# A bidirectional scan over 8 by 8 windows: bank uses and transfers in another order, C's first half in a buffer per direction, diagonals in rows of 8 KB

## Chip, cores, metric

One NeuronCore of a Trainium2 chip runs the whole program in one launch. The metric is device time of the program in microseconds (us), median of the runs. The engines are named as in the profile: PE (TensorE), DVE (VectorE), ACT (ScalarE), POOL (GpSimd), SP (SyncE, which here only issues DMAs).

## The reference

Input x is 32 x 96 x 56 x 56 floats. Layer 0 is a depthwise 7 x 7 convolution, a layer norm over channels, an MLP of 384 with GELU, and the addition of x. Layer 1 normalises each image, takes the silu, cuts it into 8 x 8 windows (49 an image, 64 time steps each) and runs a selective scan over each window in four directions: by rows, by columns, and both backwards. All in 32-bit floats:

```python
xz = xh @ in_proj_w;  xc, z = jnp.split(xz, 2, axis=-1)          # 96 -> 2 x 192
xc = silu(conv3x3_depthwise(xc) + conv_b)
xs = [x0, x1, x0 reversed, x1 reversed]                          # K = 4 directions, L = 64
x_dbl = einsum('bkdl,kcd->bkcl', xs, x_proj_w)                   # 6 rows dt, 16 rows B, 16 rows C
delta = softplus(dts @ dt_w + dt_b);  A = -exp(A_logs)
h = h * exp(delta * A) + (delta * u) * B                         # each step, 192 channels x 16 states
y = sum over states of h * C;  y = sum of the four directions + D * xs
out = x + alpha * (silu_in + (layer_norm(y) * silu(z)) @ out_proj_w)
```

## The kernel before, in words

`layer0` runs first and leaves its results in DRAM (act_d, base_d). `layer1`, where the whole change lies, works through 196 tiles of 8 windows, 512 pixels each. A body of the loop over tiles has 48 steps (STEPS1): 24 for the direction pair f = 0 (rows and rows backwards) and 24 for f = 1 (columns). Within such a phase the steps run over 6 groups J of 32 channels and the halves h = 0 (forward) and h = 1 (backward), two steps each (s = 0, 1, four windows each); PHASE_J and PHASE_H say which. The 128 partitions of state hold 32 channels times four groups of states.

At each step p the engines do:
- PE: `inputs` for step p + 1 (L1096), 32 matmul instructions that multiply the turned delta * u (du_t) with a matrix of B's values (dg) into one of two PSUM tiles dbu; it waits until scan p - 1 is done. Each second step `sum_states` (L1114) sums the states of the unit six steps back (LAG). Then `front`: the pieces of the next tile's input work and of the last tile's output, each at a step of its own.
- ACT: `decays` for step p + 4 (AHEAD), exp(delta * A) into one of six slots of state; and the pieces that belong to the step.
- DVE: the scan (L1542) over dbu and state, in place.
- POOL: each second step the product of state with C (L1021, `times_c`).

Everything that isn't scan shares one PSUM bank, pp. The list PP gives the order of its uses in a body (with the tile they work for, +1 the next, -1 the last): each use waits until the one ahead of it has been read. The tables S_... name the step of each piece: S_CEN the centring of the next tile's xa (PE), S_NORM its normalisation (DVE, writes xc), S_CONV the convolution in two parts, S_XD the product x_dbl, S_Z the gate's two products z0 and z1, S_ZSILU the silu of the gate (ACT), S_YOUT the output product (PE), S_OUT the output addition (DVE, into xa), S_BT the picking of B's rows, S_YE the copies out of yb.

Delta is made six times a tile, once per f and third j of the channels (CHAINS: step, f, j; names d00 to d12 are their later transposes). Such a chain starts at its step with a matmul into sp_p (PE, L1187); ACT then does Abs, Relu and Exp in that step, Square and Ln one step later (L_SQUARE, L_LOG), and the last Exp, the power, two steps later (L_POWER, L1398). DVE multiplies L_TIMES steps after the start (L1546) and adds L_STEP steps after it (L1555), which gives dd. POOL multiplies dd by u L_U steps after the start (`times_u`, L1035 for f = 0, L1037 for f = 1, which reads u turned). PE transposes the product through pp (L1193) at the steps in DUT, and ACT copies it to du_t.

SP issues all transfers of layer 1 in one order written out in `body`: `steps_out` (dd to DRAM, dlx) and `both_halves` (dlx back to dl, four of 256 KB, over all partitions); `c_out` (C's rows to DRAM, cd) and `c_rows` (cd to cc, four of 256 KB, L892); `b_rows_out` (B's rows b_s to DRAM, dgx) and `diagonals` (dgx to dg, L913); `shift_rows` for the convolution; `load_act` and `load_base` into xa, and `store` from xa. xa serves as input tile and as output tile, so `load_act` waits for the stores. dg holds, in each of 128 rows (time), B's 16 values in columns of their own and zeros elsewhere; it is made by writing b_s into a zeroed DRAM array with one pitch and reading it back with a shorter one.

## Time and profile before

| | us |
|---|---|
| median of 3 runs (33336.26 to 33353.55) | 33336.7 |
| profiled execution, its own time | 33388.57 |
| its span, first to last instruction | 33386.7 |
| PE matmul busy (81%) | 27060.0 |
| DVE busy (77%) | 25712.6 |
| ACT busy (74%) | 24598.6 |
| POOL busy (70%) | 23438.5 |

The first tenth of the span is layer 0, in which POOL is idle; after it all four engines stay at seven to eight tenths in every slice, which shows a loop of equal tiles. The mean granted clock of TensorE is 0.905 of full speed, and the DMA engines are about half busy. Busy shares of this kind are read together with the waits: an engine's idle time counts only where the next one waits for it.

### The profile page before, as it was taken

To read this page: it belongs to the slowest core of one execution; us is meant where nothing else is said; L and a number is where in the kernel's file an instruction comes from. 1 tells how busy PE (TensorE), PEld (TensorE's weight loads), DVE (VectorE), ACT (ScalarE), POOL (GpSimd) and SP (SyncE) were. 2 spreads that over 40 slices of the span, in tenths; PEclk is the share of its full clock that TensorE was granted. 3 is DMA by queue.
4 is the path that set the end of the run, shared out by engine and by line. 5 is a ranking of instruction groups with operands and counts; after the bars stand their busy time and mean duration, and the time that the engine had idled before them with its cause. 6 is when DMAs were issued, how large, how long until landed. Compare 5 with 4: busy or idle time off the path is not lost.

```text
span 33386.7 us, 960940 instructions
## 1 busy us (share of the span) xinstructions
PE 27060.0 (81%) x392014; PEld 10115.3 (30%) x392014; DVE 25712.6 (77%) x17727; ACT 24598.6 (74%) x38218; POOL 23438.5 (70%) x6232
## 2 busy tenths in 40 slices
PE   9998878788887878778787777888787877878787
PEld 2332333333333333323233333333332333333232
DVE  7886777777777777777777777777777777777777
ACT  4554777777777777777777777777777777777777
POOL 0000777777777777777777777777777777777777
PEclk9998889998898988898898888889898898889889
DMA  3333555555555555555555555555555555555554
GB/s 84 91 88 78 108 105 110 104 108 105 107 107 107 108 105 107 104 107 107 106 108 105 108 104 108 106 107 106 107 108 104 109 104 107 106 106 107 106 109 97
DMA packets 5791314, 3476.98 MB, mean 104 GB/s; under 512 B 3903361, under 2 KB 5107713, under 8 KB 5766337
## 3 DMA queue, kind: packets, MB, share of 16 engines
q1 hardware_dynamic: 5779408, 3345.25, 50.1%
q8 instruction: 3286, 53.84, 0.7%
q0 software_dynamic: 8560, 77.41, 0.7%
q14 instruction: 60, 0.48, 0.0%
HBM read 2736.75 MB, written 472.59 MB: 96 GB/s over the span
## 4 chain that ended last, share of the span: by engine, by line
PE 37%; ACT 20%; SPq 10%; issue 8%; DVE 7%; DMA 7%; POOL 0%; ACTq 0%; DVEq 0%; POOLq 0%
PE dbu L1096 15%; PE yb L1114 7%; DVE state L1542 6%; ACT state L1314 6%; SPq L913 4%; DMA xa<-act_d 3%; SPq L839 3%; DMA dlx<-dd 3%; PE sp_p L1187 3%; PE pp L1160 3%; SPq L870 2%; PE pp L1193 2%; ACT xd L1367 2%; ACT sp_a L1383 2%; ACT sp_y L1386 1%
## 5 line engine op out<-in xcount | busy, mean ns | idle before, releaser
L1021 POOL TENSOR_TENSOR state<-state,cc 128x2048 f32<-128x2048 f32 x4704 | 21334.8, 4546 | 6680.5 <-DVE state L1542 5712.0
L1542 DVE TENSOR_TENSOR_SCAN state<-state,dbu 128x1024 f32<-128x1024 f32 x9408 | 21049.1, 2273 | 3149.5 <-PE dbu L1096 3115.5
L1096 PE MATMUL dbu<-dg,du_t 64*32 64x256 f32 x301056 | 11240.0, 411 | 2777.6 <-DVE state L1542 2631.3
L1314 ACT ACTIVATE state<-dl,a_neg 128x512 f32<-128x512 f32 x18816 | 12267.2, 711 | 1580.6 <-PE yb L1119 984.7
L1096 PEld LDWEIGHTS dbu<-dg,du_t 64*32 64x32 f32 x301056 | 5152.4, 112 | 10038.7 <-issue 9097.7
L1114 PE MATMUL yb<-state,mask 128*32 128x512 f32 x37632 | 5691.9, 680 | 6.2 <-POOL state L1021 5.2
L1546 DVE SCALAR_TENSOR_TENSOR sp_p<-sp_p,sp_y 128x512 f32<-128x512 f32 x1176 | 822.9, 700 | 3508.7 <-ACT sp_p L1398 3508.7
L1193 PE MATMUL pp<-ident,dd 128*128 128x128 f32 x4704 | 932.3, 330 | 2055.3 <-DVE xa L1576 1385.3
L233 POOL DMA_DIRECT2D act_d<-acted x32 | 16.2, 507 | 3069.7 <-DVE mixed L504 2781.2
L449 DVE SCALAR_TENSOR_TENSOR acc<-image,cw_v,acc 96x432 f32<-96x432 f32 (+2 forms) x2912 | 1687.4, 647 | 0.0
L266 PE MATMUL conv_p<-shifted,cw 128*32 128x424 f32 (+3 forms) x12096 | 1608.3, 531 | 0.4 <-DVE b1g L418 0.4
L1383 ACT ACTIVATE sp_a<-sp_p 128x512 f32<-128x512 f32 x1176 | 703.0, 598 | 1186.4 <-PE sp_p L1187 1181.7
L1114 PEld LDWEIGHTS yb<-state,mask 128*32 128x32 f32 x37632 | 783.2, 114 | 2358.6 <-issue 2067.2
L1187 PE MATMUL sp_p<-xd,dt_l 128*128 128x512 f32 x2352 | 1418.5, 688 | 3.0 <-DVE dd L1555 1.6
L1193 PEld LDWEIGHTS pp<-ident,dd 128*128 128x128 f32 x4704 | 592.1, 162 | 2581.1 <-DVE xa L1576 1478.6
L1406 ACT ACTIVATE du_t<-pp 128x512 f32<-128x512 f32 x1176 | 686.1, 583 | 725.7 <-PE pp L1193 725.7
L1416 ACT ACTIVATE ye<-yb 128x512 f32<-128x512 f32 x1176 | 687.5, 585 | 494.7 <-PE yb L1114 494.7
L1160 PE MATMUL pp<-xs,cw 96*32 96x448 f32 (+1 forms) x7056 | 1006.1, 562 | 13.3 <-DMA xs<-ye 9.7
L1037 POOL TENSOR_TENSOR dd<-dd,u 128x512 f32<-128x512 f32 x588 | 904.2, 1538 | 0.0
L1141 PE MATMUL pp<-xa,center 96*96 96x512 f32 x392 | 344.2, 975 | 667.3 <-DMA xa<-act_d 667.3
L1422 ACT ACTIVATE yf<-pp 128x512 f32<-128x512 f32 (+1 forms) x392 | 233.0, 595 | 884.8 <-PE pp L1202 877.5
L1390 ACT ACTIVATE sp_a<-sp_y,log_bias 128x512 f32<-128x512 f32 x1176 | 849.7, 723 | 31.8
(169 smaller groups left out, 24359.9 us busy)
## 6 DMA issues: line engine op xcount, KB each, us to landing
dl<-dlx SPq DMA_DIRECT2D x4704, 256.0 KB, 4.7
cc<-cd SPq DMA_DIRECT2D x3136, 256.0 KB, 6.0
dg<-dgx SPq DMA_DIRECT2D x6272, 64.0 KB, 3.4
dlx<-dd SPq DMA_DIRECT2D x1176, 252.0 KB, 3.5
shifted<-in_x SPq DMA_DIRECT2D x384, 392.0 KB, 12.6
xs<-ye SPq DMA_DIRECT2D x1176, 112.0 KB, 3.3
xs<-ye SPq DMA_DIRECT2D x588, 128.0 KB, 3.2
image<-in_x SPq DMA_DIRECT2D x32, 1176.0 KB, 24.3
```

The costliest lines, as they stand in the source:

```text
L266: last = nc.tensor.matmul(dst[:, :, lo:hi], cw[:, cb * PCOLS + w, :], src.rearrange("p (i j) -> p i j", j=W)[:, :, lo + e:hi + e], start=t ...
L449: nc.vector.scalar_tensor_tensor(dst, src, weight, dst, ALU.mult, ALU.add).then_inc(tap_done, 1)
L913: sp.dma_start(dg[DIAG_ROWS * q:DIAG_ROWS * q + DIAG_ROWS, h, :, col:col + wide], lines[:, :, 0:wide]).then_inc(dg_in[h], 16)
L1021: nc.gpsimd.tensor_tensor(its, its, cc[:, h, :, :].rearrange("p s x -> p (s x)"), ALU.mult).then_inc(hc_done, 1)
L1096: last = nc.tensor.matmul(dst.rearrange("p m t -> p t m"), du_t[its, j, col:col + JC], by_time[:, :, MG * g:MG * g + MG], start=True, stop ...
L1114: last = nc.tensor.matmul(bank[JC * m:JC * m + JC, :].rearrange("p (k q t) -> p k q t", k=2, t=WPX), mask[:], src[:, ::-1, ::-1, ::-1] if ...
L1160: last = nc.tensor.matmul(windows(pp[32 * q:32 * q + 32, :])[:, :, :, a:c], cw[:, 3 * cb + d, :], windows(xs[:, 2 * (cb % 3) + cb // 3, :] ...
L1187: nc.tensor.matmul(sp_p[:], dt_l[:, f, j, :], xd[:, f, :], start=True, stop=True).then_inc(sp_due, 1)
L1193: last = nc.tensor.transpose(pp[:, 128 * blk:128 * blk + 128], block_of(dd[:, 1, :], blk), ident[:])
L1314: nc.scalar.activation(state[:, slot, :, m * WPX:m * WPX + WPX].rearrange("p (q k) t -> p q k t", k=2), by_place(dl[:, J // 2, 2 * h + J % ...
L1383: nc.scalar.activation(sp_a[:], sp_p[:], ACT.Abs)
L1542: nc.vector.tensor_tensor_scan(its, its, dbu[p % 2][:], 0.0, ALU.mult, ALU.add).then_inc(scan_done, 1)
```

## The change

Three kinds of edits, all in `layer1`:
1. The tables. A chain's multiplication on DVE comes four steps after its start instead of three, in the same step as the sum; POOL's product with u comes five steps after instead of four. Two chains start at 3 and 44 instead of 6 and 43. The centring of xa is at step 2 instead of 4, the output product at 42 instead of 39, the output addition at 43 instead of 41, the silu of z at 42 instead of 38, B's rows for f = 0 at 38 instead of 35; transposes, convolution part 1, silu, mean and copies move by one or two steps. PP follows.
2. Transfers. `c_out` writes plain window order in two transfers instead of four for each f, and POOL's product reads state as two halves of four windows. cc has three buffers: one for h = 0 of each f, and one shared for h = 1. `diagonals` issues four transfers of 32 rows by 8 KB for each half (16 and 1 KB pieces in eight transfers before), and the DRAM array of B has a pitch of 8 KB and 64 bytes; dg is laid out as two blocks of 32 steps, so the moving side of the dbu matmul and its destination are read and written in two parts.
3. The order in which SP issues all this.

```diff
-S_CEN, S_VAR, S_NORM = 4, 7, 9
+S_CEN, S_VAR, S_NORM = 2, 7, 9
...
-L_SQUARE, L_LOG, L_POWER, L_TIMES, L_STEP, L_U = 1, 1, 2, 3, 4, 4
-S_ZSILU = 38
...
+L_SQUARE, L_LOG, L_POWER, L_TIMES, L_STEP, L_U = 1, 1, 2, 4, 4, 5
+S_ZSILU = 42
...
-DIAG_ROWS = 16
-DIAG_PITCH = 512
-DIAG_PAD = 256
...
+DIAG_ROWS = 32
+DIAG_WIDE = 4 * DIAG_ROWS * NS
+DIAG_PITCH = DIAG_WIDE + NS
...
-        dg = sb("dg", [128, 2, 4, TQ * NS])
+        dg = sb("dg", [128, 2, TQ // DIAG_ROWS, DIAG_WIDE])
...
-        cc = sb("cc", [128, 2, 2, STEP])
+        cc = sb("cc", [128, 3, TW, MG * WPX])
...
-        dgx = nc.dram_tensor("dgx", (8, 129 * DIAG_PITCH), F32, kind="Internal").ap()
+        dgx = nc.dram_tensor("dgx", (2, 128 * DIAG_PITCH), F32, kind="Internal").ap()
...
+
+        def slot_of_c(f, h):
+
+            return 2 if h else f
...
-                        for k in range(2):
-                            sp.dma_start(cd[f, h].rearrange("s (v k) g m t -> k (g m) (s v) t", k=2)[k],
-                                         halves(xd[top:top + NS, f, :])[:, k, :].rearrange("n (q t) -> n q t", t=WPX)
-                                         ).then_inc(cd_in[f], 16)
+                        sp.dma_start(cd[f, h].rearrange("w g m t -> (g m) w t"),
+                                     xd[top:top + NS, f, :].rearrange("n (w t) -> n w t", t=WPX)).then_inc(cd_in[f], 16)
...
                     phase = T * 2 + f
+                    before = phase - (1 if h else 2)
+                    copied = T * CDS + CDS
+                    multiplied = before * UPP + (LAST_STEP[h] // 2 + 1)
                     if h == 0:
-                        sp.wait_ge(cd_in[f], T * CDS + CDS)
-                    if later(phase):
-                        sp.wait_ge(hc_done, phase * UPP + (LAST_STEP[h] // 2 + 1 - UPP))
+                        sp.wait_ge(cd_in[f], copied)
+
+                    summed = (f, h) == (1, 0) and not isinstance(T, int)
+                    if not summed and not (isinstance(before, int) and before < 0):
+                        sp.wait_ge(hc_done, multiplied)
                     for g in range(NG):
-                        src = cd[f, h].rearrange("s w g m t -> g (s w) (m t)")[g]
-                        sp.dma_start(cc[JC * g:JC * g + JC, h, :, :].rearrange("p s (w x) -> p (s w) x", w=WPS),
-                                     src.unsqueeze(0).broadcast_to([JC, TW, MG * WPX])).then_inc(cc_in[h], 16)
+                        src = cd[f, h].rearrange("w g m t -> g w (m t)")[g]
+                        sp.dma_start(cc[JC * g:JC * g + JC, slot_of_c(f, h), :, :], src.unsqueeze(0).broadcast_to([JC, TW, MG * WPX])).then_inc(cc_in[h], 16)
...
-                    spots = dgx[:, DIAG_PAD:DIAG_PAD + 128 * DIAG_PITCH].rearrange("k (p x) -> p k x", x=DIAG_PITCH)
-                    sp.dma_start(spots[:, :, 0:NS], b_s[:]).then_inc(dg_out, 16)
+                    for h in range(2):
+                        rows = dgx[h].rearrange("(p x) -> p x", x=DIAG_PITCH)[:, 0:DIAG_WIDE]
+                        sp.dma_start(rows.rearrange("p (k x) -> p k x", k=4)[:, :, 0:NS],
+                                     b_s[:, 4 * h:4 * h + 4, :]).then_inc(dg_out, 16)
...
-                    sp.wait_ge(dg_out, phase * 16 + 16)
-                    wide = DIAG_ROWS * NS
+                    sp.wait_ge(dg_out, phase * 32 + 32)
                     for q in range(128 // DIAG_ROWS):
-                        first = DIAG_PAD + q * DIAG_ROWS * DIAG_PITCH
-                        lines = dgx[4 * h:4 * h + 4, first:first + DIAG_ROWS * (DIAG_PITCH - NS)].rearrange(
-                            "k (r x) -> r k x", x=DIAG_PITCH - NS)
-                        col = q * DIAG_ROWS % TQ * NS
-                        sp.dma_start(dg[DIAG_ROWS * q:DIAG_ROWS * q + DIAG_ROWS, h, :, col:col + wide],
-                                     lines[:, :, 0:wide]).then_inc(dg_in[h], 16)
+                        lines = bass.AP(dgx.tensor, (128 * h + DIAG_ROWS * q) * DIAG_PITCH,
+                                        [[DIAG_WIDE, DIAG_ROWS], [1, DIAG_WIDE]])
+                        sp.dma_start(dg[DIAG_ROWS * q:DIAG_ROWS * q + DIAG_ROWS, h, q % (TQ // DIAG_ROWS), :],
+                                     lines).then_inc(dg_in[h], 16)
...
                     if has(b):
+                        c_rows(b, 1, 0)
                         b_rows_out(b, 1)
                         steps_out(b, 1, 0)
                         both_halves(b, 1, 0)
                     if has(b + 1):
                         shift_rows(b)
                     if has(b):
+                        diagonals(b, 1, 0)
                         steps_out(b, 1, 1)
                         both_halves(b, 1, 1)
-                        diagonals(b, 1, 0)
-                        c_rows(b, 1, 0)
                         steps_out(b, 1, 2)
                         diagonals(b, 1, 1)
                         both_halves(b, 1, 2)
                         c_rows(b, 1, 1)
                     if has(b + 1):
                         c_out(b, 0)
+                        c_rows(b + 1, 0, 0)
+                        steps_out(b + 1, 0, 0)
+                        both_halves(b + 1, 0, 0)
                         c_out(b, 1)
                         b_rows_out(b + 1, 0)
-                        steps_out(b + 1, 0, 0)
-                        both_halves(b + 1, 0, 0)
                         steps_out(b + 1, 0, 1)
+                        diagonals(b + 1, 0, 0)
                         both_halves(b + 1, 0, 1)
                     if has(b - 1):
                         store(b, 0)
-                    if has(b + 1):
-                        diagonals(b + 1, 0, 0)
-                        c_rows(b + 1, 0, 0)
-                    if has(b - 1):
                         store(b, 1)
                     if has(b + 1):
                         diagonals(b + 1, 0, 1)
-                        steps_out(b + 1, 0, 2)
-                        both_halves(b + 1, 0, 2)
                     if has(b + 2):
                         if has(b - 1):
                             sp.wait_ge(stored, b * STORES)
                         else:
                             sp.wait_ge(pp_ready, uses_before(b, "cen") + 1)
                         load_act(b + 2)
+                    if has(b + 1):
+                        steps_out(b + 1, 0, 2)
+                        both_halves(b + 1, 0, 2)
...
-                    its = state[:, slot, :, :].rearrange("p w x -> p (w x)")
-                    nc.gpsimd.tensor_tensor(its, its, cc[:, h, :, :].rearrange("p s x -> p (s x)"),
+                    its = state[:, slot, :, :].rearrange("p (q k) x -> p k q x", k=2)
+                    nc.gpsimd.tensor_tensor(its, its, cc[:, slot_of_c(f, h), :, :].rearrange("p (k q) x -> p k q x", k=2),
                                             ALU.mult).then_inc(hc_done, 1)
...
-                                by_time = dg[its, h, 2 * k + s, :].rearrange("p (t n) -> p t n", n=NS)
-                                last = nc.tensor.matmul(dst.rearrange("p m t -> p t m"), du_t[its, j, col:col + JC],
-                                                        by_time[:, :, MG * g:MG * g + MG], start=True, stop=True)
+                                block = slice((2 * k + s) * DIAG_ROWS * NS, (2 * k + s + 1) * DIAG_ROWS * NS)
+                                by_time = dg[its, h, :, block].rearrange("p q (t n) -> p q t n", n=NS)
+                                last = nc.tensor.matmul(dst.rearrange("p m (q t) -> p q t m", t=DIAG_ROWS),
+                                                        du_t[its, j, col:col + JC],
+                                                        by_time[:, :, :, MG * g:MG * g + MG], start=True, stop=True)
```

The order of instructions at three places. First DVE at steps 40 and 41 of a tile in the loop, the fifth chain (d01) and the output; "state" rows are scans, sp_p the chain's multiplication, dd its sum, xa the output addition. Before:

```order
L1545 REGISTER_ALU
L1546 SCALAR_TENSOR_TENSOR sp_p<-sp_p,sp_y 128x512 [waits sp_act_1]
L1539 ISA
L1540 ISA [waits da_done_1]
L1542 SCALAR_TENSOR_TENSOR state<-state,dbu0 128x1024 [waits dbu_ready_1]
L1553 REGISTER_ALU [waits sp_mul_1]
L1555 TENSOR_TENSOR dd<-sp_p,sp_r 128x512 [waits hd_done_1,dl_out]
L1574 REGISTER_ALU
L1575 REGISTER_ALU [waits pp_ready]
L1576 SCALAR_TENSOR_TENSOR xa<-pp,alp,xa 96x512 [waits base_in_1]
L1540 ISA
L1542 SCALAR_TENSOR_TENSOR state<-state,dbu1 128x1024 [waits dbu_ready_1]
```

The same engine and chain in the changed kernel:

```order
L1549 REGISTER_ALU
L1550 SCALAR_TENSOR_TENSOR sp_p<-sp_p,sp_y 128x512 [waits sp_act_1]
L1557 REGISTER_ALU [waits sp_mul_1]
L1559 TENSOR_TENSOR dd<-sp_p,sp_r 128x512 [waits hd_done_1,dl_out]
L1544 ISA
L1546 SCALAR_TENSOR_TENSOR state<-state,dbu1 128x1024 [waits dbu_ready_1]
L1543 ISA
L1544 ISA [waits da_done_1]
L1546 SCALAR_TENSOR_TENSOR state<-state,dbu0 128x1024 [waits dbu_ready_1]
L1578 REGISTER_ALU
L1579 REGISTER_ALU [waits pp_ready]
L1580 SCALAR_TENSOR_TENSOR xa<-pp,alp,xa 96x512 [waits base_in_1]
```

The multiplication has moved behind a scan and stands directly ahead of the sum, and the output addition stands two scans further on.

Second ACT, the same chain: L1394 is its logarithm (L1398 after the change) and L1398 its power (L1402), z the silu of the gate. Before:

```order
L1314 ACTIVATE state<-dl,a_neg 128x8x64 [waits ysum_done_1]
L1314 ACTIVATE state<-dl,a_neg 128x8x64
L1394 ACTIVATE sp_a<-sp_a,log_bias 128x512 [waits sp_sq_1]
L1353 ISA
L1356 ACT_TABLE_LOAD [waits g_done_1]
L1356 ACTIVATE z<-zi 128x1024 [waits pp_read]
L1510 ACT_TABLE_LOAD
L1398 ACTIVATE sp_p<-sp_a,log_bias 128x512 [waits sp_ln_1]
L1314 ACTIVATE state<-dl,a_neg 128x8x64 x2
```

In the changed kernel, from the logarithm on:

```order
L1398 ACTIVATE sp_a<-sp_a,log_bias 128x512 [waits sp_sq_1]
L1402 ACTIVATE sp_p<-sp_a,log_bias 128x512 [waits sp_ln_1]
L1318 ACTIVATE state<-dl,a_neg 128x8x64 x2
L1420 ACTIVATE ye1<-yb1 128x512 [waits ysum_done_1]
L1315 REGISTER_ALU
L1318 ACTIVATE state<-dl,a_neg 128x8x64 [waits ysum_done_1]
L1318 ACTIVATE state<-dl,a_neg 128x8x64 x3
L1315 REGISTER_ALU
L1318 ACTIVATE state<-dl,a_neg 128x8x64 [waits ysum_done_1]
L1318 ACTIVATE state<-dl,a_neg 128x8x64
L1357 ISA
L1360 ACT_TABLE_LOAD [waits g_done_1]
```

The silu of z with its two table loads has moved out from between logarithm and power and stands behind the decays of later steps.

Third SP at the end of the loop's body, from the last store of the output on; xa<-act_d is the load of the next input tile. Before:

```order
L913 DMA dg<-dgx 16x4x256 [waits dg_out,dbu_ready_1]
L913 DMA dg<-dgx 16x4x256 x7
L860 REGISTER_ALU
L861 DMA dlx<-dd 1024x1x63 [waits dl_done_1]
L868 ISA [waits da_done_1]
L870 DMA dl<-dlx 32x4x512 [waits dl_out]
L870 DMA dl<-dlx 32x4x512 x3
L957 REGISTER_ALU
L812 ISA [waits stored_1]
L812 DMA xa<-act_d 96x512
```

In the changed kernel:

```order
L916 DMA dg<-dgx 32x2048 [waits dg_out,dbu_ready_1]
L916 DMA dg<-dgx 32x2048 x3
L956 REGISTER_ALU
L814 ISA [waits stored_1]
L814 DMA xa<-act_d 96x512
L862 REGISTER_ALU
L863 DMA dlx<-dd 1024x1x63 [waits dl_done_1]
L870 ISA [waits da_done_1]
L872 DMA dl<-dlx 32x4x512 [waits dl_out]
L872 DMA dl<-dlx 32x4x512 x3
```

The load of xa now stands ahead of the last chain's transfers instead of behind them, and the diagonals ahead of it are four transfers instead of eight.

## Rows read from the trace of the kernel before

**Rows 1.** Windows, one stretch: us, busy and count by engine, PEclk, DMA share, GB/s
```profile
14000.00:15600.00 1600.00, 1265.14 (x19878) 480.65 (x19878) 1221.70 (x685) 1211.16 (x1909) 1238.71 (x323) 0.90 0.53 107
```

**Rows 2.** The page's costliest groups: busy, mean ns, idle before and who ended it
```profile
L1021 POOL TENSOR_TENSOR state<-state,cc 128x2048 f32<-128x2048 f32 x4704 | 21334.8, 4546 | 6680.5 <-DVE state L1542 5712.0
...
L1542 DVE TENSOR_TENSOR_SCAN state<-state,dbu 128x1024 f32<-128x1024 f32 x9408 | 21049.1, 2273 | 3149.5 <-PE dbu L1096 3115.5
...
L1096 PE MATMUL dbu<-dg,du_t 64*32 64x256 f32 x301056 | 11240.0, 411 | 2777.6 <-DVE state L1542 2631.3
```

**Rows 3.** Waits over the whole span: us in total, times, longest us
```profile
DVE sp_p L1546 <- ACT sp_p L1398: 3508.7, 1176, 45.1
...
DVE state L1542 <- PE dbu L1096: 3115.5, 2340, 8.6
...
PE dbu L1096 <- DVE state L1542: 2631.3, 1911, 5.7
...
PE pp L1193 <- DVE xa L1576: 1385.3, 194, 7.1
...
POOL state L1021 <- DMA cc<-cd: 960.6, 191, 7.6
...
PE pp L1141 <- DMA xa<-act_d: 667.3, 195, 13.0
...
PE pp L1193 <- DVE xc L1559: 604.8, 195, 3.1
```

**Rows 4.** Timeline of DVE, one tile: start us, us, instruction, idle before it
```profile
15612.07 0.70 DVE L1546 SCALAR_TENSOR_TENSOR sp_p<-sp_p,sp_y 128x512 f32<-128x512 f32 x1 [2.46 <-ACT sp_p L1398]
15612.68 0.67 DVE L1559 TENSOR_TENSOR xc<-xc,pp 96x512 f32<-96x512 f32 x1
...
15631.01 0.70 DVE L1546 SCALAR_TENSOR_TENSOR sp_p<-sp_p,sp_y 128x512 f32<-128x512 f32 x1 [1.71 <-ACT sp_p L1398]
...
15648.48 0.70 DVE L1546 SCALAR_TENSOR_TENSOR sp_p<-sp_p,sp_y 128x512 f32<-128x512 f32 x1 [2.05 <-ACT sp_p L1398]
...
15651.87 11.26 DVE L1542 TENSOR_TENSOR_SCAN state<-state,dbu 128x1024 f32<-128x1024 f32 x5
...
15693.26 0.70 DVE L1546 SCALAR_TENSOR_TENSOR sp_p<-sp_p,sp_y 128x512 f32<-128x512 f32 x1 [3.89 <-ACT sp_p L1398]
...
15710.68 0.70 DVE L1546 SCALAR_TENSOR_TENSOR sp_p<-sp_p,sp_y 128x512 f32<-128x512 f32 x1 [5.18 <-ACT sp_p L1398]
...
15730.78 0.70 DVE L1546 SCALAR_TENSOR_TENSOR sp_p<-sp_p,sp_y 128x512 f32<-128x512 f32 x1 [2.59 <-ACT sp_p L1398]
...
15766.99 0.68 DVE L1559 TENSOR_TENSOR xc<-xc,pp 96x512 f32<-96x512 f32 x1
```

**Rows 5.** Timeline of ACT in the same tile, around the silu of z
```profile
15706.29 1.28 ACT L1356 ACT_TABLE_LOAD   x1
15707.58 1.06 ACT L1356 ACTIVATE z<-zi 128x1024 f32<-128x1024 f32 x1
15708.66 1.28 ACT L1510 ACT_TABLE_LOAD   x1
```

**Rows 6.** Timeline of PE in the same tile, the second convolution
```profile
15660.99 2.53 PE L1160 MATMUL pp<-xs,cw 96*32 96x512 f32 x12
```

**Rows 7.** SyncE's issues at the tile's end; a crowded stretch (windows); landing of xa
```profile
15735.81 6.20 SPq L913 DMA_DIRECT2D dg<-dgx  x8
...
15748.08 0.34 SPq L812 DMA_DIRECT2D xa<-act_d  x1
...
15652.80:15658.20 5.40, 5.40 (x104) 1.91 (x96) 5.30 (x3) 3.77 (x7) 5.40 (x3) 1.00 1.05 214
...
xa<-act_d SPq DMA_DIRECT2D x196, 192.0 KB, 5.6
```

**Rows 8.** Groups of instructions: POOL's products with u, two directions
```profile
L1037 POOL TENSOR_TENSOR dd<-dd,u 128x512 f32<-128x512 f32 x588 | 904.2, 1538 | 0.0
...
L1035 POOL TENSOR_TENSOR dd<-dd,u 128x512 f32<-128x512 f32 x588 | 752.6, 1280 | 120.1 <-DVE dd L1555 120.1
```

24 lines of the change are left out of this document (11 added, 13 removed).

## Prediction, made before the changed kernel ran

> **What bounds the kernel now.** I read the rates first: in an undisturbed stretch of the second layer PE is busy 1265.14 of 1600 us, POOL 1238.71, DVE 1221.70, ACT 1211.16 [rows 1]. Nobody is full. A tile of 512 pixels takes 154.3 us, from one xc<-xc,pp on DVE to the next (15612.68 to 15766.99) [rows 4], so per tile PE works 122.0, POOL 119.5, DVE 117.8 and ACT 116.8. There are 196 tiles (1176 of the sp_p instructions of DVE, six a tile [rows 3]), 30.2 ms of the 33.4; the first layer isn't touched. A microsecond a tile is 196 us.
>
> Next the groups: the time is in 9408 scans on DVE (48 a tile), the 32 matmuls that fill dbu for each (11240.0 us / 9408 = 1.19 us a step), and 4704 multiplications by C on POOL, 24 a tile [rows 2]. dbu has two buffers: PE may fill step p+1 only when scan p-1 is done. DVE and PE walk in step, and a stop of either becomes one of the other.
>
> Then who waits for whom [rows 3], divided by 196: DVE 17.9 us a tile for ACT's last softplus step (sp_p), 15.9 for dbu. PE stands 13.4 for the scans, 7.1 for the output addition (xa), 3.1 for the normalisation (xc), 3.4 for the load of xa. The first three of PE's, 23.6, are DVE standing: xa and xc stand behind a wait for sp_p in DVE's order. DVE's rows show them [rows 4]: 2.46, 1.71, 2.05, 3.89, 5.18 and 2.59 us, 17.88 in one tile. So what bounds the tile is not an engine but the way sp_p -> ACT -> DVE, six times: PE makes the matmul, ACT needs six functions, and three steps later DVE stops for the result and with it everything. The longest has its cause in ACT's rows: between logarithm and power stand two table loads of 1.28 and z's silu of 1.06, 3.62 us [rows 5].
>
> **The change, part by part.** Steps are the 48 of a tile.
>
> *Softplus (L_TIMES 3 to 4).* Each of the six multiplications on DVE now stands one scan later, directly ahead of its sum. Five scans in a row take 11.26 us [rows 4], 2.25 each; that much more time ACT has. The six waits become 0.21, 0, 0, 1.64, 2.93 and 0.34. The 2.93 goes altogether, since z's silu moves from step 38 to 42, behind the power of that chain (step 39): 3.62 is more than 2.93. What is left is 2.2 us, so 15.7 of 17.9 go. The cost: sum and product are now neighbours on DVE, the second waits for the first to be written. No row has this pair; between nothing and one whole product (0.70 [rows 4]) each; I take 0.2, so 1.2 a tile. The new chain positions (6 to 3, 43 to 44) leave ACT the same four steps.
>
> *How much of 15.7 reaches the end.* At best all, since PE stood through it. But at 154.3 - 15.7 = 138.6 us PE would be busy 88%, and its work is lumpy: a step with the second convolution holds 2.53 us [rows 6] beside 1.19 of dbu, against a scan of 2.25. Only one buffer lies between, so DVE's wait for dbu (15.9) must grow; so far PE caught up while DVE stood. At worst everything is taken over, 0. I take two thirds, 10.5 us, nearer to the upper end, because what stands now is PE as well as DVE in the same moments.
>
> *Bank order, output.* Before, PE turns inputs (d00) at step 40 right behind yout at 39, into the one bank pp, which DVE frees with the output addition at its step 41: 7.1 us [rows 3]. Now yout is at 42, the addition at 43, and z0 uses the bank at 43, after dbu of step 44, which needs scan 42, the same scan as the addition. PE's 1.19 us cover the addition (0.7, as the normalisation's 0.67 [rows 4]), so nothing of the 7.1 remains. It is already in the sum above, since DVE's stop of 5.18 made most of it. New: the addition can wait about 1 us for yout. Normalisation at step 9 has now no softplus wait ahead of it (chain 6 becomes 3): PE's 3.1 falls to scan plus addition less dbu, 2.25 + 0.7 - 1.19 = 1.8: +1.3 us. b0 at 38 instead of 35, conv, silu and mean each a step earlier: 0 to 1, and I take 0.
>
> *xa.* The load of xa waits for the eight stores of the output, and PE centres it at step 2 instead of 4, while the addition comes at 43 instead of 41: 7 steps instead of 11. In exchange the load goes ahead of the last chain's transfers; before it came after them, from 15735.81 (diagonals) to 15748.08, 12.3 us [rows 7]. Saved and lost 4 steps (4 x 3.2 = 12.8) cancel: the 3.4 stays. Ends: 0 and 6.
>
> *Diagonals.* 16 transfers of 256 KB a tile instead of 32 of 64 KB: 4.2 instead of 2.1 MB. At the 214 GB/s of a crowded stretch [rows 7] the extra 2.1 MB are 9.8 us of transfer a tile; DMA is half idle (0.53 [rows 1]), and each half is asked for four steps before it is used, 12 us against 4.9 for 1 MB plus issue. Hidden, 0; if the xa load stood behind the whole of 1 MB, 4.9 more. SP issues 16 fewer of them and 4 fewer for C, and 2 more for B, so it is earlier if anything.
>
> *C.* The first half has a buffer for each direction, so it's loaded early. POOL's waits for it, 4.9 us a tile [rows 3], go; nobody waits for POOL in that place (the sum stands six steps behind), so 0. The price: the product on POOL reads state by a pattern of 2 x 4 x 256 instead of one run of 2048. The nearest rows are the products for the two directions of u [rows 8]: plain 1280 ns, turned 1538. So 4546 lies between 4546 and 4546 x 1.2 = 5462; runs of 256 are far nearer to plain, I take 4546. The dbu matmul's moving pattern is cut in two pieces of 32 steps and the same 4-element runs; no row shows it, 0 to +20% by the same pair; I take 0.
>
> Here the Trainium skill speaks ("GPSIMD Engine Reference", section Performance pitfalls for Q7 kernels): an inner step over 8 bytes costs half as much again. The new pattern's inner step is 4 bytes, so by that rule the price is nothing. The rows for u charge 20% for a 32-byte step, less than the rule; they agree in direction.
>
> For the xa load the skill's "DMA: Bandwidth & Descriptors" (section Queues, rings and completion order) speaks against the change: each DMA engine takes descriptors in ring order, so a load issued right behind 1 MB waits for it. The load lands after 5.6 us [rows 7], and in the trace it is issued right behind the 1 MB of dl, so that wait is already in its time; by the rule the time would be that of the lateness rival below with 4.9 us, by mine 0.
>
> **Sum a tile:** 10.5 + 1.3 - 1.2 = 10.6, rounded 10.5; times 196 = 2058 us. The profiled execution took 33388.6 (span 33386.7): 31331. The median of the shown runs is 51.9 lower: 31279, said as 31300.
>
> **Rivals.**
> 1. *The waits change hands.* PE takes over two thirds of what DVE gives up, or the xa load is late. For: all four engines at 117 to 122 us, one dbu buffer; DVE's wait for dbu of 15.9 is already as large. Against: PE's 23.6 on DVE. A third of 15.7 is 5.2 a tile: 33337 - 1020 = 32300. With the xa load later by 4.9 us instead and all else as forecast: 31300 + 960 = 32260.
> 2. *The strided product costs what the turned one does.* 24 x 5.46 = 131.1, and with its other work (119.5 - 24 x 4.546 = 10.4) POOL has 141.5 a tile. It couldn't be under that; with some 5% of waits 149: 33337 - 5.3 x 196 = 32300.
> 3. *Slower: POOL's product costs more than any row.* 24 products and 10.4 fill 154.3 when one takes 6.0 us; from there each 0.1 us costs 2.4 a tile, 470 us in all. At 6.5 us: 166.4 a tile, 35700. For it: state is the tile that DVE scans at the same time, and the product alone is 71% of the tile. Against: the run is 256 long, and the turned row is only 20% dearer.
> 4. *Better than forecast:* all of 15.7, and 3.4 of xa: 19.1 a tile, 29600. The granted clock, 0.90 here [rows 1], can also rise when PE stops less; I don't count on it.
>
> **Chances.** Forecast 0.62, with its own range 30700 to 31900; rival 1 0.17, rival 2 0.07, rival 3 (and a matmul slower by its pattern, same sign) 0.09, rival 4 0.05. Range 30700 to 32800: it takes in rivals 1 and 2 and leaves out 3 and 4, and a little of each edge. A measurement of this kernel tells 0.2%, 67 us, from no change. Faster 0.88, same 0.03, slower 0.09; the 0.03 is where waits change hands entirely.
>
> **What would show it.** DVE's waits for ACT sp_p about 430 us over all instead of 3508.7; none near 5 us. PE waiting for DVE xa near 0 and for xc about 350. PE's wait for the scans down from 2631.3 to under 1500, DVE's for dbu up from 3115.5, by up to a thousand. POOL's product at 4.5 us, no waits for cc. PE's wait for xa<-act_d near 667. dg<-dgx 3136 times 256 KB, landing in 4 to 6 us. A tile of 144 us. I'd be wrong if POOL's product is at 5.4 or more, if PE's wait for xa<-act_d exceeds 1500, or if DVE's wait for dbu grows by 2000: then the two thirds were too much.

## The result and the profile after

The changed kernel takes 29826.59 us (median of 4 runs, 29776.7 to 29890.3), against 33345.12 of the kernel before in the same measurement: ratio 0.8945, 95% interval 0.8923 to 0.8967. That is 3519 us, 17.95 us for each of 196 tiles. The forecast was 10.5 a tile, 31300 us, with a range from 30700; the time lies below the range. The direction was right, the size was not.

First the page of the changed kernel, part 1 (busy time, share, count), and the groups of its part 5 that answer to [rows 2]:

```profile
PE 26001.3 (87%) x392014; PEld 9954.7 (33%) x392014; DVE 25708.9 (86%) x17727; ACT 24568.4 (83%) x38218; POOL 23413.4 (79%) x6232
...
L1023 POOL TENSOR_TENSOR state<-state,cc 128x2048 f32<-128x2048 f32 x4704 | 21327.7, 4555 | 2214.6 <-DVE state L1546 1353.6
...
L1546 DVE TENSOR_TENSOR_SCAN state<-state,dbu 128x1024 f32<-128x1024 f32 x9408 | 20932.5, 2269 | 2322.1 <-PE dbu L1099 2314.4
...
L1099 PE MATMUL dbu<-dg,du_t 64*32 64x256 f32 x301056 | 10795.6, 393 | 2560.9 <-DVE state L1546 2035.5
```

DVE, ACT and POOL work as long as before (25708.9 against 25712.6 for DVE); they only stand less. POOL's product over two halves of state takes 4555 ns, against 4546. PE is the exception: with the same 392014 instructions its busy time fell from 27060.0 to 26001.3, and the matmul into dbu from 411 to 393 ns. The mean granted clock rose from 0.905 to 0.964. That answers a part of the question before any experiment: PE's busy time is 1059 us less, and it fell with a higher clock. How much of that reached the end is another question, because PE isn't busy all the time.

The waits of the changed kernel over its span (total, times, longest), the counterparts of [rows 3]:

```profile
DVE state L1546 <- PE dbu L1099: 2314.4, 2234, 11.7
...
PE dbu L1099 <- DVE state L1546: 2035.5, 2233, 2.3
...
POOL state L1023 <- DMA cc<-cd: 857.7, 185, 8.2
...
PE pp L1197 <- DVE xc L1563: 256.3, 188, 1.6
...
DVE xa L1580 <- PE pp L1227: 244.4, 196, 7.9
...
PE pp L1145 <- DMA xa<-act_d: 237.1, 140, 13.0
...
DVE dd L1559 <- DVE sp_p L1550: 226.6, 1147, 0.2
...
DVE sp_p L1550 <- ACT sp_p L1402: 144.9, 197, 45.5
```

DVE's wait for ACT's power fell from 3508.7 to 144.9. The wait of PE for the output addition (1385.3) is not in the list any more. But DVE's wait for dbu, which the forecast let grow by up to a thousand, fell from 3115.5 to 2314.4, and PE's wait for the load of xa from 667.3 to 237.1. POOL's wait for C, which was to go with the third buffer, is still there: 857.7, against 960.6. In one tile the timeline of DVE shows the new order, the pair at the fifth chain and the output addition behind two scans (start, us, idle before):

```profile
15697.48 0.67 DVE L1550 SCALAR_TENSOR_TENSOR sp_p<-sp_p,sp_y 128x512 f32<-128x512 f32 x1
...
15698.35 0.69 DVE L1559 TENSOR_TENSOR dd<-sp_p,sp_r 128x512 f32<-128x512 f32 x1 [0.20 <-DVE sp_p L1550]
...
15704.51 0.75 DVE L1580 SCALAR_TENSOR_TENSOR xa<-pp,alp,xa 96x512 f32<-96x512 f32 x1 [1.10 <-PE pp L1227]
...
15705.17 8.81 DVE L1546 TENSOR_TENSOR_SCAN state<-state,dbu 128x1024 f32<-128x1024 f32 x4
```

The product (sp_p) has no wait at all, the sum waits 0.20 for it, and the output addition waits 1.10 for the matmul.

SyncE's issues at the end of the same tile, from the product's transfers on, to be held beside [rows 7]:

```profile
15707.10 11.63 SPq L841 DMA_DIRECT2D out<-xa  x8
...
15718.86 1.84 SPq L916 DMA_DIRECT2D dg<-dgx  x4
...
15721.10 0.33 SPq L814 DMA_DIRECT2D xa<-act_d  x1
```

Eight stores take 11.63 us, the four transfers of the diagonals 1.84, and the load of xa goes out 14.0 us after the first store. And the landing times (issues, KB each, us from issue to landing), which the forecast did not ask about except for dg:

```profile
cc<-cd SPq DMA_DIRECT2D x3136, 256.0 KB, 7.6
...
dg<-dgx SPq DMA_DIRECT2D x3136, 256.0 KB, 5.0
...
dlx<-dd SPq DMA_DIRECT2D x1176, 252.0 KB, 5.7
...
xa<-act_d SPq DMA_DIRECT2D x196, 192.0 KB, 6.0
```

Before, cc landed after 6.0 us, dlx after 3.5, xa after 5.6, and dl, which isn't shown, after 4.7 (5.2 now). All of them are later now.

### The profile page after: what moved, and what is told of

It reads as the page before. It is cut to its first block, busy times and chain, and to the rows that moved or that the text cites. A ratio compares the mean times of both kernels' runs of the same rounds, so it can differ in the third digit from the quotient of the medians.

```text
span 29775.0 us, 957773 instructions
## 1 busy us (share of the span) xinstructions
PE 26001.3 (87%) x392014; PEld 9954.7 (33%) x392014; DVE 25708.9 (86%) x17727; ACT 24568.4 (83%) x38218; POOL 23413.4 (79%) x6232
## 4 chain that ended last, share of the span: by engine, by line
PE 34%; DVE 13%; issue 13%; ACT 11%; SPq 8%; DMA 5%; POOL 4%; DVEq 0%; ACTq 0%; POOLq 0%
PE dbu L1099 16%; DVE state L1546 12%; PE yb L1118 6%; SPq L841 5%; ACT state L1318 4%; POOL state L1023 4%; PE pp L1164 3%; DMA cc<-cd 2%; DMA xa<-act_d 2%; SPq L916 2%; PE sp_p L1191 2%; ACT xd L1371 1%; PE pp L1219 1%; PE pp L1212 1%; DMA dlx<-dd 1%
## 5 line engine op out<-in xcount | busy, mean ns | idle before, releaser
L1023 POOL TENSOR_TENSOR state<-state,cc 128x2048 f32<-128x2048 f32 x4704 | 21327.7, 4555 | 2214.6 <-DVE state L1546 1353.6
L1546 DVE TENSOR_TENSOR_SCAN state<-state,dbu 128x1024 f32<-128x1024 f32 x9408 | 20932.5, 2269 | 2322.1 <-PE dbu L1099 2314.4
L1099 PE MATMUL dbu<-dg,du_t 64*32 64x256 f32 x301056 | 10795.6, 393 | 2560.9 <-DVE state L1546 2035.5
L1118 PE MATMUL yb<-state,mask 128*32 128x512 f32 x37632 | 5367.7, 639 | 44.2 <-issue 39.6
L1037 POOL TENSOR_TENSOR dd<-dd,u 128x512 f32<-128x512 f32 x588 | 751.8, 1279 | 991.2 <-PE pp L1197 885.5
L1191 PE MATMUL sp_p<-xd,dt_l 128*128 128x512 f32 x2352 | 1337.4, 651 | 6.6 <-DVE dd L1559 5.1
L1197 PE MATMUL pp<-ident,dd 128*128 128x128 f32 x4704 | 777.7, 288 | 633.4 <-DVE xc L1563 256.3
L1559 DVE TENSOR_TENSOR dd<-sp_p,sp_r 128x512 f32<-128x512 f32 x1176 | 813.2, 692 | 236.6 <-DVE sp_p L1550 226.6
L1197 PEld LDWEIGHTS pp<-ident,dd 128*128 128x128 f32 x4704 | 517.4, 143 | 1321.3 <-issue 499.3
L1550 DVE SCALAR_TENSOR_TENSOR sp_p<-sp_p,sp_y 128x512 f32<-128x512 f32 x1176 | 797.7, 678 | 144.9 <-ACT sp_p L1402 144.9
L1039 POOL TENSOR_TENSOR dd<-dd,u 128x512 f32<-128x512 f32 x588 | 907.2, 1543 | 5.2 <-PE pp L1197 5.2
L1394 ACT ACTIVATE sp_a<-sp_y,log_bias 128x512 f32<-128x512 f32 x1176 | 845.6, 719 | 25.5
L1402 ACT ACTIVATE sp_p<-sp_a,log_bias 128x512 f32<-128x512 f32 x1176 | 813.6, 692 | 38.3
```

The source lines that it names most:

```text
L1023: nc.gpsimd.tensor_tensor(its, its, cc[:, slot_of_c(f, h), :, :].rearrange("p (k q) x -> p k q x", k=2), ALU.mult).then_inc(hc_done, 1)
L1039: nc.gpsimd.tensor_tensor(windows(dd[:, 1, :]), windows(dd[:, 0, :]), turned(u[:, j, :]), ALU.mult).then_inc(hd_done, 1)
L1099: last = nc.tensor.matmul(dst.rearrange("p m (q t) -> p q t m", t=DIAG_ROWS), du_t[its, j, col:col + JC], by_time[:, :, :, MG * g:MG * g + ...
L1118: last = nc.tensor.matmul(bank[JC * m:JC * m + JC, :].rearrange("p (k q t) -> p k q t", k=2, t=WPX), mask[:], src[:, ::-1, ::-1, ::-1] if ...
L1191: nc.tensor.matmul(sp_p[:], dt_l[:, f, j, :], xd[:, f, :], start=True, stop=True).then_inc(sp_due, 1)
L1197: last = nc.tensor.transpose(pp[:, 128 * blk:128 * blk + 128], block_of(dd[:, 1, :], blk), ident[:])
```

## Experiments

Each was compared with the kernel before in the same series of runs; ratios carry their 95% interval. In these series the median of the kernel before lies between 33345 and 33418 us, so a difference of under 100 us between kernels of different series is read from the ratios. Theory A is that the stops of DVE for softplus held PE as well and come back whole; B is the prediction's, that PE takes a third of them; S is that the order of SyncE's issues holds the rest.

**One number in the kernel before (times4).**

```diff
-L_SQUARE, L_LOG, L_POWER, L_TIMES, L_STEP, L_U = 1, 1, 2, 3, 4, 4
+L_SQUARE, L_LOG, L_POWER, L_TIMES, L_STEP, L_U = 1, 1, 2, 4, 4, 4
```

> The kernel before with one number changed: L_TIMES 3 to 4, so that each of the six softplus products on DVE stands one scan later, directly ahead of its sum. Theory A (the softplus stops held PE and DVE together, so all of a removed stop reaches the end, and PE's clock rises on top): of the six waits 0.21, 0, 0, 1.64, 2.93 and 0.34 stay, 12.8 us a tile go, 1.2 come back for the pair on DVE; 11.6 x 196 = 2270 us: about 31050 us, a little under it with the clock; DVE's wait for sp_p about 1000 us, its wait for dbu not above 3115. Theory B (the two thirds of the prediction: PE is late next): 7.3 a tile, about 31900, and DVE's wait for dbu grows by 700 or more. Theory C (the gain lies in the bank order and in SP's transfers): under 800 us, above 32500.

Measured: 31484.73, ratio 0.9436 (0.9420 to 0.9452), 1861 us. It lies between A and B. The waits of this kernel say why:

```profile
DVE state L1542 <- PE dbu L1096: 3359.3, 2637, 9.6
...
PE dbu L1096 <- DVE state L1542: 1308.4, 1487, 2.6
...
DVE sp_p L1546 <- ACT sp_p L1398: 870.2, 587, 44.4
...
PE pp L1141 <- DMA xa<-act_d: 1011.7, 195, 13.0
...
PE dbu L1096 <- DMA dg<-dgx: 464.5, 318, 5.7
```

The stops fell to 870.2, as A expected, and DVE's wait for dbu grew by 244, not by 700. What is new are the two DMA lines: the load of xa (667.3 before) and the diagonals (9.2 before). PE waits for them 344 and 455 us more, which took a part of what the stops gave.

**With the silu of z at step 42 (times4_zsilu42).**

```diff
-L_SQUARE, L_LOG, L_POWER, L_TIMES, L_STEP, L_U = 1, 1, 2, 3, 4, 4
-S_ZSILU = 38
+L_SQUARE, L_LOG, L_POWER, L_TIMES, L_STEP, L_U = 1, 1, 2, 4, 4, 4
+S_ZSILU = 42
```

> The kernel before with L_TIMES 3 to 4 and S_ZSILU 38 to 42, so that the silu of z with its two table loads no longer stands between logarithm and power of the fifth chain. Theory A: 2.9 us a tile more than the kernel with L_TIMES alone, about 570 us: 30450; the longest wait of DVE for sp_p falls under 2.5 us, PE's wait for the output addition from 1385 to under 700 in total. Theory B: another two thirds, 380 us less: 31500. Theory C: no difference from the kernel with L_TIMES alone, within 100 us.

Measured: 30993.64, ratio 0.9290 (0.9270 to 0.9310), 491 us more than with L_TIMES alone; A had 570. PE's wait for the output addition had fallen from 1385.3 to 844.9 with L_TIMES and falls to 283.5 here, though the bank order is still the old one: most of this wait came from DVE's stops for softplus, as the prediction said, not from the order of the bank. The loads of xa and the diagonals still cost PE 1018.0 and 541.9.

**The layouts alone (transfers_only)**, with all tables and SP's order of before. The edits are those of `c_out`, `c_rows`, `b_rows_out`, `diagonals`, `times_c` and `inputs` in the diff above.

> The kernel before with the new layouts alone: cd and cc in window order with two transfers of C's rows per direction, cc with a buffer per direction for the first half, diagonals by four transfers of 32 rows of 8 KB, the cut patterns of the dbu matmul and of POOL's product. The tables and the order in which SP issues are those of before. Theory A: nothing but a slightly earlier xa, 33250 to 33400, POOL's product at 4.55 us. Theory C: SP was the way at the end of a tile (20 us of the chain of waits), 16 diagonal issues and 4 of C less bring 3 us a tile there, 32700.

Measured: 33769.68, ratio 1.0120 (1.0099 to 1.0141): 424 us slower. Neither theory had that. Its wait and landing times:

```profile
DVE state L1549 <- PE dbu L1102: 3496.7, 2566, 10.2
```

```profile
cc<-cd SPq DMA_DIRECT2D x3136, 256.0 KB, 8.2
...
dg<-dgx SPq DMA_DIRECT2D x3136, 256.0 KB, 5.7
```

PE's wait for xa is as before (674.8 against 667.3); DVE's wait for dbu grew by 381 us, and cc lands after 8.2 us instead of 6.0. PE's idle time ahead of the dbu matmuls for which the profile shows no releaser grew from 80.6 to 272.6 us, so the way by which the transfers hold PE is not fully seen.

**C's layout alone (c_layout_only)**: as the last, with the diagonals of before.

> The kernel before with C's new layout alone: C's rows in window order by two transfers a direction, three buffers, POOL's product over two halves of state; the diagonals, tables and SP's order are those of before. Theory E (the 424 us that the new layouts cost in the kernel before come from the diagonals' doubled bytes): 33200 to 33400, no difference from before. Theory K (they come from C's layout, POOL's product or cd): 33700 to 33850.

Measured: 33359.37, ratio 0.9989 (0.9978 to 1.0001). No difference. So the 424 us belong to the new form of the diagonals, and neither POOL's pattern nor a buffer more does anything by itself in the old order. That form is three things: double the bytes in half as many transfers, B's rows written in two transfers instead of one, and the dbu matmul's pattern cut in two. The last can be left out: in the changed kernel's tile 32 of these matmuls take 1.09 or 1.10 us, against 1.09 before. The bytes remain the likely cause; no run doubled them alone.

**All tables, nothing else (tables_only).**

> The kernel before with all tables of the changed kernel (bank order, steps, L_TIMES 4, L_U 5) but its own layouts, cc buffers, diagonals and order of SP's issues. Theory A: nearly everything of the gain, except what the load of xa costs, which is asked for two steps earlier here and still stands behind the last chain's transfers: PE's wait for xa<-act_d 10 us a tile instead of 3.4, so 29830 + 1500, about 31300. Theory C' (the transfers hide anyway): 29850 within 150.

Measured: 32466.99, ratio 0.9727 (0.9710 to 0.9743). Far from both expectations: the tables contain the two numbers that alone gave 2352, and yet bring only 879. The other tables lose 1473 us, 7.5 a tile, as long as the order is the old one. The waits:

```profile
DVE state L1540 <- PE dbu L1094: 4610.6, 2350, 15.2
...
PE pp L1139 <- DMA xa<-act_d: 1788.7, 196, 14.1
...
PE dbu L1094 <- DMA dg<-dgx: 711.4, 221, 6.1
```

PE stands 1788.7 us for xa and 711.4 for the diagonals. In one tile, SyncE's issues and PE's instruction that waits:

```profile
15622.52 4.14 SPq L837 DMA_DIRECT2D out<-xa  x4
...
15626.87 4.45 SPq L911 DMA_DIRECT2D dg<-dgx  x8
...
15631.69 1.78 SPq L890 DMA_DIRECT2D cc<-cd  x4
...
15633.99 4.70 SPq L837 DMA_DIRECT2D out<-xa  x4
...
15638.79 4.31 SPq L911 DMA_DIRECT2D dg<-dgx  x8
...
15649.81 0.34 SPq L810 DMA_DIRECT2D xa<-act_d  x1
```

```profile
15655.28 2.02 PE L1139 MATMUL pp<-xa,center 96*96 96x512 f32 x2 [10.34 <-DMA xa<-act_d]
```

Between the first store (15622.52) and the load of xa (15649.81) lie 27.3 us; in the kernel before it was 28.4 (15719.72 to 15748.08), in the changed kernel it is 14.0. Diagonals and C stand between the stores, and the last chain ahead of the load. The output addition comes two steps later and the centring two steps earlier than in the tables of before, so PE stands 10.34 us. The prediction had let these four steps cancel against the new order; here they stand without it.

**The load of xa behind the last chain again (after_load_late)**, in the changed kernel.

```diff
                     if has(b + 1):
                         diagonals(b + 1, 0, 1)
+                        steps_out(b + 1, 0, 2)
+                        both_halves(b + 1, 0, 2)
...
                         load_act(b + 2)
-                    if has(b + 1):
-                        steps_out(b + 1, 0, 2)
-                        both_halves(b + 1, 0, 2)
```

> The changed kernel with the load of xa issued behind the last chain's transfers of the tile again, as it stood before; all else as changed. That chain's sum is only at step 48, so the load must wait for it, for its transfer to DRAM to land (5.7 us) and for four issues: some 8 us later. Theory S (SP's order around the load of xa is what lets the other gains through): PE's wait for xa from 237 to 1700 us, the run near 31200. Theory T (the load has slack): under 30000.

Measured: 31043.30, ratio 0.9307 (0.9290 to 0.9324), 1217 us slower than the changed kernel; PE's wait for xa is 1496.2. Near what S expected.

**C's first half in one buffer (after_c_one)**, with its transfers behind the last use by POOL again.

```diff
-        cc = sb("cc", [128, 3, TW, MG * WPX])
+        cc = sb("cc", [128, 2, TW, MG * WPX])
-            return 2 if h else f
+            return h
-                    before = phase - (1 if h else 2)
+                    before = phase - 1
-                    summed = (f, h) == (1, 0) and not isinstance(T, int)
+                    summed = False
...
                         c_out(b, 0)
-                        c_rows(b + 1, 0, 0)
                         steps_out(b + 1, 0, 0)
...
                         diagonals(b + 1, 0, 0)
+                        c_rows(b + 1, 0, 0)
                         both_halves(b + 1, 0, 1)
```

(c_rows(b, 1, 0) moves likewise behind both_halves(b, 1, 1).)

> The changed kernel with C's first half in a single buffer for both directions, so that its transfers wait for POOL's last product of the phase before and stand where they stood before in SP's order. Theory G (POOL's waits for C cost nothing, since the sum stands six steps behind): within 0.3% of the changed kernel, 29750 to 29950. Theory H (SP waits for POOL in that place and everything behind it, diagonals and stores, is late): PE waits for dg and xa, 2 to 5 us a tile, 30200 to 30800.

Measured: 32847.33, ratio 0.9846 (0.9829 to 0.9862): 3021 us slower than the changed kernel, 15.4 a tile. H had the mechanism and a fraction of the size. Who SyncE waits for, its issues and PE in one tile:

```profile
SPq L897 <- POOL state L1023: 2194.0, 223, 11.6
```

```profile
15656.58 1.72 SPq L916 DMA_DIRECT2D dg<-dgx  x4
...
15669.85 1.79 SPq L897 DMA_DIRECT2D cc<-cd  x4
...
15674.54 11.08 SPq L841 DMA_DIRECT2D out<-xa  x8
...
15687.88 0.33 SPq L814 DMA_DIRECT2D xa<-act_d  x1
```

```profile
15693.27 2.02 PE L1145 MATMUL pp<-xa,center 96*96 96x512 f32 x2 [14.38 <-DMA xa<-act_d]
```

SyncE stands 11.55 us between 15656.58 + 1.72 and 15669.85, until POOL has read the buffer (2194.0 us in all, 193.0 in the changed kernel). The stores are behind this wait in its queue, the load of xa behind the stores, and PE stands 14.38 us. PE's wait for xa grew by 2314 us in all, which is most of the 3021. POOL had work until 15688.99 and then stood 17.66 us itself, for the half of C that is issued behind the load of xa; its wait for C grew from 857.7 to 3982.6, but PE's wait for POOL's states did not (4.9 us in all), so that stop isn't seen to hold PE. The run changes two things at once, the buffer and the place of C's transfers. In this order the C transfers stand ahead of both groups of stores; in the kernel before they stood between them, so the run bounds the danger of the place rather than restoring it.

**L_TIMES undone in the changed kernel (after_times3).**

```diff
-L_SQUARE, L_LOG, L_POWER, L_TIMES, L_STEP, L_U = 1, 1, 2, 4, 4, 5
+L_SQUARE, L_LOG, L_POWER, L_TIMES, L_STEP, L_U = 1, 1, 2, 3, 4, 5
```

> The changed kernel with one number undone: L_TIMES 4 back to 3, the sum still at four steps. Theory A (stops of DVE for sp_p reach the end whole, and PE's clock falls with them): the waits for sp_p come back at about 2.3 us each, less 1.2 for the pair, 12 a tile: 32150 us, more than the 1861 us that the same number gave in the kernel before, because there new waits for dg and xa took part of it. Theory D (SP's order at the tile's end is now the bound, so one number moves little): under 31000.

Measured: 31345.13, ratio 0.9402 (0.9372 to 0.9432), 1519 us. Less than A expected: the waits for sp_p came back as 2682.3 and DVE's wait for dbu fell by 977 to 1337.4. Of 2537 us of waits for sp_p that L_TIMES removes here, 1519 reach the end, 0.60; the prediction's 10.5 - 1.2 of 15.7 is 0.59. So in this kernel PE did catch up while DVE stood, as the prediction thought of the whole change. Why more of it arrives in another surrounding (order_two_numbers, below) was not tested.

**The silu undone in the changed kernel (after_zsilu38).**

```diff
-S_ZSILU = 42
+S_ZSILU = 38
```

> The changed kernel with the silu of z back at step 38, between logarithm and power of the fifth chain. In the kernel before this move was worth 491 us. Theory A: DVE waits for that chain 2 to 3 us a tile again, 30300 to 30450. Theory L (the output's addition now stands two steps behind that chain and the bank isn't waited for, so the stop is caught up): under 30000.

Measured: 30508.22, ratio 0.9135 (0.9107 to 0.9164), 682 us slower by the medians and 634 by the ratios (0.9135 against 0.8945), a little above A's range. DVE's wait for sp_p grew by 538 only and its wait for yout by 265 (244.4 to 509.8), so the silu costs more than the stop that it makes.

**The diagonals of before in the changed kernel (after_diag16)**: DIAG_ROWS 16, pitch 512, eight transfers a half, the old dg.

> The changed kernel with the diagonals of before: eight transfers of 16 rows in pieces of 1 KB a half, half the bytes, the old pitch and dg layout. The kernel with the new layouts alone had been 1.2% slower than before. Theory E (the doubled bytes make every transfer around them land later, and that cost is still paid): faster than the changed kernel by 0.5 to 1.2%, 29500 to 29680, cc<-cd landing near 6.3 us instead of 7.6. Theory F (SP's issue time, 3.6 to 4.8 us for eight against 1.8 for four, counts at the tile's end where the load of xa stands behind them): slower, 30100 to 30400, PE's wait for xa up by 2 us a tile.

Measured: 29526.07, ratio 0.8856 (0.8838 to 0.8874): 300 us faster than the changed kernel, as E expected. Landing times of this kernel:

```profile
dlx<-dd SPq DMA_DIRECT2D x1176, 252.0 KB, 3.5
...
xa<-act_d SPq DMA_DIRECT2D x196, 192.0 KB, 2.6
```

The load of xa, 192 KB, lands after 2.6 us behind half a megabyte of diagonals and after 6.0 behind a whole one. dlx, whose landing SyncE waits for six times a tile, takes 3.5 instead of 5.7: SyncE's wait for it is 2777.2 us in all against 4019.3. PE's wait for xa is 69.1 instead of 237.1, DVE's for dbu 1915.8 instead of 2314.4. A load issued behind more bytes landed later, on the same queue. The prediction had weighed this: by the Trainium skill ("DMA: Bandwidth & Descriptors", section Queues, rings and completion order) a DMA engine takes descriptors in ring order. The landing times agree with it; I had let it cost nothing. The order decides what is hit: in transfers_only, with the same bytes in the old order, xa lands after 5.6 us as before and dlx after 3.7.

**Centring at step 4 in the changed kernel (after_cen4)**: S_CEN 2 to 4.

> The changed kernel with xa centred at step 4 instead of 2. Theory S (what is left of PE's wait for xa, 237 us, and the slow clock behind it goes): 29500 to 29650. Rival (the centring at 4 meets the matmul of the chain at 3 and the squares come too late for the normalisation at 9): 29900 to 30200, PE's wait for xc up from 256.

Measured: 29702.79, ratio 0.8898 (0.8878 to 0.8919), 124 us by the medians; its interval ends just below the changed kernel's (0.8923 to 0.8967), so it is a small gain, some 0.5%, less than S expected. PE's wait for xa is 12.8 us in all. The move of the centring to step 2 is no part of the gain.

**A transpose one step earlier (diag16_d00_43)**: bank order yout, d00, z0, z1, DUT 43, S_Z [44, 45], with the diagonals of before.

> The changed kernel with the diagonals of before (29526 us) and the transpose d00 at step 43, ahead of z0 at 44, instead of 44 behind z0 at 43. POOL waits 885 us in all for this transpose before its next product with u (one buffer in dd). Theory M (POOL, at 88% the fullest engine in a tile, holds the tile): 2 to 3 us a tile less, 29000 to 29200. Theory N (POOL's wait there is slack, sums stand six steps behind): 29450 to 29600.

Measured: 29590.34, ratio 0.8861 (0.8844 to 0.8879), the same as after_diag16. POOL's wait for the transpose fell from 880.7 to 234.4, and its wait for the scans grew from 1236.2 to 1812.4, nearly as much. N: POOL does not hold the tile.

**SP's order and C's buffers with the old tables (order_old_tables)**; diagonals of before.

> The kernel before (its tables, its diagonals of 16 rows) with C's new layout and three buffers and the changed kernel's order of SP's issues. Theory S1 (the order only lets gains through that the tables make; PE's wait for xa of 667 us is all there is to win): 32700 to 33100. Theory S2 (the order is a gain by itself of over 1000 us): under 32300. Null: 33300 to 33400, the softplus stops cover the waits of the tile's end.

Measured: 32619.94, ratio 0.9756 (0.9739 to 0.9774), 793 us. S1's kind of gain, just past its range (32700 to 33100): PE's wait for xa fell from 667.3 to 13.5, and DVE's wait for dbu by 835:

```profile
DVE sp_p L1551 <- ACT sp_p L1403: 3610.7, 1176, 45.6
...
PE dbu L1101 <- DVE state L1547: 2659.3, 1944, 6.4
...
DVE state L1547 <- PE dbu L1101: 2280.9, 1835, 7.4
```

c_layout_only differs from this kernel by the order alone, and brought nothing: the order makes the gain. That the order needs the third buffer is made likely by after_c_one; no run has this order with two buffers and nothing else changed.

**The same with the two numbers (order_two_numbers)**: L_TIMES 4, S_ZSILU 42.

> As order_old_tables, with L_TIMES 4 and the silu of z at 42; bank order, chains and all other steps of before. The same two numbers with the old order gave 30994. Theory S (what held that kernel are the waits for xa, 1018 us, and for the diagonals, 542, both of SP's order): both gone, 1560 us less: about 29450 to 29700, and then the bank order is worth at most some 100 us. Theory P (the bank order and the chains' places carry the rest): 30300 to 30800.

Measured: 29829.83, ratio 0.8926 (0.8911 to 0.8941), 3583 us below its kernel before, 2790 below order_old_tables. It is 130 us above S's range and far below P's:

```profile
DVE sp_p L1551 <- ACT sp_p L1403: 501.0, 392, 45.4
...
PE dbu L1101 <- DVE state L1547: 1551.6, 1668, 2.5
...
DVE state L1547 <- PE dbu L1101: 1936.0, 1850, 8.4
```

With this order the two numbers are worth 14.2 us a tile; with the old order 12.0. A kernel with the old bank order stands at the changed kernel's time; against after_diag16, which has the same diagonals, it is slower by 1.2 us a tile.

**The version that beats both (best_diag16_cen4)**: the changed kernel with the diagonals of before and centring at 4.

> The changed kernel with the diagonals of before and xa centred at step 4. Singly they gave 300 and 124 us. Both work on PE's wait for xa in part (237 us in the changed kernel), so they don't add up whole: 29400 to 29500; if the centring's share was that wait alone, 29500 to 29560, no gain over the kernel with the diagonals of before.

Measured: 29524.60 (5 runs), ratio 0.8833 (0.8820 to 0.8845); 0.8945 for the changed kernel, 0.8856 for after_diag16, whose interval it touches. The gain over the changed kernel is nearly all the diagonals'; centring at 4 adds little or nothing to it, since after_diag16 already has PE's wait for xa at 69.1.

## Why the prediction missed

One way from the kernel before to the changed one, in four steps, in us per tile of 196:

| part | forecast | measured | from |
|---|---|---|---|
| two numbers: softplus stops, with the pair's cost | 10.5 - 1.2 | 14.2 | order_two_numbers less order_old_tables |
| SP's order and C's buffers | 0 | 4.0 | order_old_tables |
| bank order, chains, other steps | 1.3 | 1.2 | after_diag16 less order_two_numbers (0.8856 to 0.8926 of 33369 is 234 us) |
| diagonals with double the bytes | 0 | -1.5 | after less after_diag16 |
| sum | 10.6 | 17.9 | 17.95 measured |

Each step starts where the last one ended, so the sum must come out; it proves nothing. And the sizes hold on this way only. The two numbers are worth 12.0 with the old order and 14.2 with the new one, and taken out of the changed kernel one at a time 7.7 and 3.5. The order is worth 4.0 with the old tables and some 15 with the new ones (tables_only less after_diag16). The other tables are worth 1.2 in the new order and -7.5 in the old one. The prediction sized every part by itself in the old kernel, and the parts depend on each other.

*The waits that go: right but for C and for the scans.* 15.7 of 17.9 us were to go; 17.2 went (3508.7 to 144.9). The pair on DVE was taken at 0.2 and waits 0.20 (226.6 us in 1147 times). The output addition's new wait was to be 1 us and is 1.25 (244.4 / 196). PE's wait for xc was to be 350 and is 256.3. PE's wait for the scans was to fall under 1500 and is 2035.5. POOL's product was taken at 4546 and is 4555, so rivals 2 and 3 fell. The Trainium skill ("GPSIMD Engine Reference", section Performance pitfalls for Q7 kernels) charges a read with an inner step over 8 bytes; here the step is 4, and the trace agrees that nothing is charged.

*The step that failed first: "How much of 15.7 reaches the end ... I take two thirds".* It was to be 10.5; with the pair's 1.2 taken off 9.3. In the pair of runs that differs in the two numbers alone (order_old_tables, order_two_numbers) 14.2 arrived; there DVE's wait for sp_p fell by 3109.7 us, 15.9 a tile, so nine tenths of it arrived. The reason given for the loss was that DVE's wait for dbu must grow. In that pair it did not: it fell from 2280.9 to 1936.0. It isn't refuted for every surrounding: L_TIMES alone raised this wait by 244 in the kernel before, where 0.71 of the removed waits arrived, and by 977 in the changed kernel, where 0.60 did. So two thirds is a fair size for L_TIMES alone and too little for both numbers with the new order; what decides between them stays open. One thing that works against the loss is the clock. Between the two kernels of the pair PE's busy time fell from 26751.7 to 25808.8 us with the same instructions, 4.8 us a tile. PE's timeline in one tile of the kernel before shows how (start, us, idle before), with two windows from the same stretch (us, busy and count of PE, PEld, DVE, ACT and POOL, granted clock, DMA share, GB/s):

```profile
15696.30 1.96 PE L1096 MATMUL dbu<-dg,du_t 64*32 64x256 f32 x32 [2.38 <-DVE state L1542]
...
15706.62 1.09 PE L1096 MATMUL dbu<-dg,du_t 64*32 64x256 f32 x32
```

```profile
15696.00:15698.00 2.00, 1.71 (x32) 0.77 (x32) 2.00 (x3) 1.71 (x3) 0.30 (x1) 0.50 0.21 31
...
15706.60:15708.00 1.40, 1.11 (x33) 0.49 (x32) 0.00 (x0) 1.39 (x2) 1.40 (x1) 1.00 0.05 12
```

Another 32 of the same matmuls take 1.96 us behind a stop of 2.38, at a granted clock of 0.50 (1.2 GHz), and 1.09 without a stop ahead of them, at 1.00 (2.4 GHz). In the tile of the changed kernel shown above the clock is 1.00 from 15690 to 15720, where PE's longest stop is 1.58 us. So a stop of DVE cost itself, and then slowed what PE had to do next. The prediction named the clock in its last rival and did not count it. That the clock turned the growth into a fall is argued from these busy times and not shown; no run held the stops and changed the clock alone.

*The step that failed second: xa, "Saved and lost 4 steps (4 x 3.2 = 12.8) cancel: the 3.4 stays".* PE's wait for xa, 667.3, went to 237.1. The 12.3 us saved were read from 15735.81 to 15748.08, which takes in diagonals that stay ahead of the load (1.84 us of them in the changed kernel), and leaves out what went from between the stores. tables_only shows the loss without the gain (PE's wait for xa 1788.7), order_old_tables the gain without the loss. The order takes more out of the way than the transfers ahead of the load: C's first half, which stood between the two groups of stores, is issued before them. So the load goes out 14.0 us after the first store instead of 28.4: 14.4 are saved, not 12.3. The order as a whole, put at 0, is worth 4.0 us a tile with the old tables, 3.3 of it the wait for xa.

*The step that failed third: C, "nobody waits for POOL in that place (the sum stands six steps behind), so 0".* In the old order 0 was right (c_layout_only). POOL's own wait for C was looked at; it hardly changed (960.6 to 857.7), so what it costs was not tested. SyncE's was not looked at: in the kernel before it waited 771.1 us for POOL ahead of C's transfers, in the changed kernel 193.0, and stores and load are queued behind that wait. after_c_one prices one buffer with the later place at 15.4 us a tile in the new order.

*The fourth: diagonals, "Hidden, 0".* They are there in time themselves, in 5.0 us, inside the 4 to 6 that were expected. Their neighbours land later, and the kernels with the new form are slower, by 300 us in the changed kernel and 424 in the one before. Of the upper bound of 4.9 us that was named, 1.5 came.

*Where a number came out by luck.* "Bank order" was put at 1.3 because PE's wait for xc would fall when chain 6 moves to 3, and this step measures 1.2. But that wait had already fallen from 537.1 to 162.7 with the two numbers, with the chain still at 6, and is 219.7 after the step. The 1.2 comes from elsewhere; nearest lie PE's wait of 478.3 for du_t, which is gone, and DVE's for the normalisation's input (433.6 to 226.4).

*The rivals.* Number 4, better than forecast, had a chance of 0.05 and 29600 us: all of 15.7 and all of xa's 3.4. It is the nearest of the five, but its parts are not those that were measured: it takes no pair off, lets the diagonals cost nothing and does not count on the clock. Rival 1's case against itself, PE's 23.6 us on DVE, was the row to believe: PE stood longer for DVE than DVE for ACT.

## What to carry to other kernels

When two engines walk in lockstep and the trace shows both standing at once behind a third, most of the stop can come back, but not a fixed part of it: here 0.60 (L_TIMES alone in the changed kernel) to 0.90 (both numbers, with the new order of transfers). A part sized alone in the old kernel can be worth several times as much, or less than nothing, beside the other parts (the order of the transfers 4.0 or 15, the tables 1.2 or -7.5), so ask of each what has to change with it. Look at what is queued on the DMA-issuing engine behind each of its waits: a buffer more can be worth what stands behind the wait that it removes, more than what the reader of the buffer waits. And weigh the bytes of a transfer by its neighbours on the queue: here fewer and larger pieces with double the bytes landed in time, and the kernel was still 1% slower.

## What the runs showed of the hardware

- The granted clock is higher in the kernels with fewer stops: 0.905 in the kernel before, 0.919 at 32467 us, 0.942 at 31485, 0.952 at 30994, 0.973 at the best one. PE's busy time for 392014 instructions, the matmuls into dbu in the same form, went from 27060.0 to 25775.1. In one tile of the kernel before a stop of 2.38 us was followed by matmuls at 0.50; in a stretch of the changed kernel with stops of 1.58 us at most the clock stayed at 1.00.
- The landing time of a small transfer depends on what was issued ahead of it: 192 KB of xa in 2.6 us behind half a megabyte of diagonals, in 6.0 behind a whole one.
- A GpSimd product over two interleaved halves in runs of 1 KB costs next to nothing against one run of 8 KB: 4555 against 4546 ns.
